# First window of a two-layer transformer kernel: query and key rotated apart, value product split around the transposes, load order changed

## The diff under test

SyncE loads the query's bias and the two rotation tables right behind the first weights; the second tile's rows, which came ahead of all weights, now come behind the second weights, and the biases of key and value after them. VectorE adds the bias to the query and rotates it, then does the same for the key, with one operation for each half in place of one for both; the value's bias is added last. TensorE takes the first half of the first tile's value product before the transposes of query and key and the second half after them; the second tile's query and key products come behind the first tile's scores. The weighing for the first job and the job itself move later. The two loads on ScalarE's queue share one semaphore.

```diff
@@ -297,12 +298,13 @@
                     sp.dma_start(urgent[n][:, at], part_source(part)[:, at]).then_inc(urgent_loaded[2 * n + half], 16)
                     if n == 0 and half == 0:
                         load_first(0)
-            load_first(1)
             weights.load(sp, 0)
-            weights.load(sp, 1)
-            sp.dma_start(bqkv[:].rearrange("p a b -> p (a b)"), dram["b_qkv0"].partition_broadcast(P)).then_inc(const_loaded, 16)
+            sp.dma_start(bqkv[:, 0], dram["b_qkv0"][0:D].partition_broadcast(P)).then_inc(const_loaded, 16)
             sp.dma_start(cos[:], dram["cos"]).then_inc(const_loaded, 16)
             sp.dma_start(sin[:], dram["sin"]).then_inc(const_loaded, 16)
+            weights.load(sp, 1)
+            load_first(1)
+            sp.dma_start(bqkv[:, 1:3].rearrange("p a b -> p (a b)"), dram["b_qkv0"][D:3 * D].partition_broadcast(P)).then_inc(bias_loaded, 16)
             weights.load(sp, 2)
...
+            def add_bias(w, p, n):
+                wait(dve, qkv_mm, 3 * w + n + 1)
+                if w == 0 and n == 0:
+                    dve.wait_ge(const_loaded, 48)
+                if w == 0 and n == 1:
+                    dve.wait_ge(bias_loaded, 16)
+                to = (qk[:, 0:D], qk[:, D:2 * D], v[:, p])[n]
+                dve.tensor_tensor(to, ps_mm[:, n % 2, :], bqkv[:, n, :], ALU.add).then_inc(qkv_out, 1)
+
+            def rotate_first(n):
+
+                heads, half = slice(8 * n, 8 * n + 8), slice(n * D, (n + 1) * D)
+                dve.wait_ge(qkv_out, n + 1)
+                dve.tensor_tensor(rot_h[:, heads, 0, :], qk_h[:, heads, 1, :],
+                                  sin[:, 0:DH // 2].unsqueeze(1).to_broadcast([P, 8, DH // 2]), ALU.mult).then_inc(rope_part, 1)
+                dve.tensor_tensor(rot_h[:, heads, 1, :], qk_h[:, heads, 0, :],
+                                  sin[:, DH // 2:DH].unsqueeze(1).to_broadcast([P, 8, DH // 2]), ALU.mult).then_inc(rope_part, 1)
+                dve.tensor_tensor(qkr[:, half].rearrange("p (h d) -> p h d", d=DH), qk[:, half].rearrange("p (h d) -> p h d", d=DH),
+                                  cos[:].unsqueeze(1).to_broadcast([P, 8, DH]), ALU.mult).then_inc(rope_part, 1)
+                dve.wait_ge(rope_part, 3 * (n + 1))
+                i = dve.tensor_tensor(qkr[:, half], qkr[:, half], rot[:, half], ALU.add)
+                if n == 1:
+                    i.then_inc(rope_done, 1)
+
+            def first_step():
+
+                add_bias(0, 0, 0)
+                rotate_first(0)
+                weights.rest_lo(dve, 0)
+                add_bias(0, 0, 1)
+                rotate_first(1)
+                split_rows(1, 1)
+                weights.rest_lo(dve, 1)
+                add_bias(0, 0, 2)
...
             def step(s_):
                 w1, p1, _ = back(s_, 1)
                 w2, p2, _ = back(s_, 2)
                 w3, p3, k3 = back(s_, 3)
+                if w1 == 0:
+                    first_step()
+                    return
+                if w2 == 0:
+                    maxima(w2)
+                    weights.rest_lo(dve, 2)
...
                 if s_ in REST_NEXT:
                     next_weights.rest_lo(dve, REST_NEXT[s_])
-                if live(w2, N):
-                    wait(dve, score_mm, w2 + 1)
-                    dve.tensor_reduce(negmax[:], ps_s[:].rearrange("p a (h k) -> p (a h) k", k=P), AX.X, ALU.max,
-                                      negate=True).then_inc(max_done, 1)
-                if s_ in WEIGH_AT:
+                if w2 == 0:
+                    probabilities(w2)
+                elif live(w2, N):
+                    maxima(w2)
+                if s_ in WEIGH_AT and w2 != 0:
                     weigh(WEIGH_AT[s_])
                 if live(w1, N):
-                    wait(dve, qkv_mm, 3 * w1 + 2)
-                    dve.tensor_tensor(qk[:, D:2 * D], ps_mm[:, 1, :], bqkv[:, 1, :], ALU.add).then_inc(qkv_out, 1)
+                    add_bias(w1, p1, 1)
                 for t, _ in stage0(s_):
                     normalise(t)
-                if live(w2, N):
-
-                    for i in range(2):
-                        heads = slice(4 * i, 4 * i + 4)
-                        wait(dve, exp_done, 2 * w2 + i + 1)
-                        dve.reciprocal(rsum[:, heads], sums[:, heads]).then_inc(rsum_done, 1)
-                        wait(dve, rsum_done, 2 * w2 + i + 1)
-                        dve.tensor_tensor(pr[:, heads], pr[:, heads], rsum[:, heads].unsqueeze(2).to_broadcast([P, 4, P]),
-                                          ALU.mult).then_inc(pr_done, 1)
+                if live(w2, N) and w2 > 0:
+                    probabilities(w2)
                 if live(w1, N):
...
-                    wait(dve, rope_part, 3 * w1 + 3)
+                    add_bias(w1, p1, 2)
+                    wait(dve, rope_part, 3 * w1 + 6)
                     dve.tensor_tensor(qkr[:], qkr[:], rot[:], ALU.add).then_inc(rope_done, 1)
-                    if w1 == 0:
-                        weights.rest_lo(dve, 1)
-                        weights.rest_lo(dve, 2)
+                if w2 == 0:
+                    weigh(WEIGH_AT[s_])
                 for t, w0 in stage0(s_)[:1]:
                     split_rows(t, w0)
+                if w3 == 0:
+                    finish_job(0)
...
@@ -681,14 +723,17 @@
                                 c == 0, c == C - 1)
                 mm.then_inc(qkv_mm, 1)
 
-            def project_first(n):
+            def project_first(n, chunks=range(C)):
 
                 pe.wait_ge(weights.loaded[n], 16)
-                for c in range(C):
+                if n == 2:
+                    pe.wait_ge(qkv_out, 1)
+                for c in chunks:
                     if n == 0:
                         pe.wait_ge(first_chunk, c + 1) if c < C - 1 else pe.wait_ge(affine_done, 1)
                     mm = pe.matmul(ps_mm[:, n % 2, :], hf_first[:, c, :], wqkv[n].raw[:, c, :], start=c == 0, stop=c == C - 1)
-                mm.then_inc(qkv_mm, 1)
+                if chunks[-1] == C - 1:
+                    mm.then_inc(qkv_mm, 1)
...
@@ -701,10 +746,6 @@
                 w1, p1, _ = back(s_, 1)
                 w2, p2, _ = back(s_, 2)
                 w3, p3, _ = back(s_, 3)
-                if w2 == 0:
-                    wait(pe, hl_done, AT0[w1])
-                    wait(pe, qkv_out, 3 * w1)
-                    project(w1, p1, 0)
                 if live(w2, N):
                     wait(pe, rope_done, w2 + 1)
                     wait(pe, prt_out, 2 * w2)
@@ -712,11 +753,13 @@
                         for c in range(C):
                             mm = pe.transpose(ps_t[:, i, c * P:(c + 1) * P], qkr[:, i * D + c * P:i * D + (c + 1) * P], common.ident[:])
                         mm.then_inc(qkt_mm, 1)
-                if w2 == 0:
-                    project(w1, p1, 1)
-                elif w1 == 0:
+                if w1 == 0:
                     project_first(0)
                     turn(1)
+                    project_first(1)
+                    project_first(2, range(C // 2))
+                elif w2 == 0:
+                    project_first(2, range(C // 2, C))
                 elif live(w1, N):
                     wait(pe, hl_done, AT0[w1])
                     wait(pe, qkv_out, 3 * w1)
@@ -731,14 +774,13 @@
                         at = slice(64 * (h % 2), 64 * (h % 2) + 64)
                         mm = pe.matmul(score(h), qkt[at, 0, h // 2, :], qkt[at, 1, h // 2, :], start=True, stop=True)
                     mm.then_inc(score_mm, 1)
-                if w1 == 0:
-                    project_first(1)
-                    pe.wait_ge(qkv_out, 1)
-                    project_first(2)
-                elif live(w1, N):
-                    if w2 > 0:
-                        wait(pe, gated_done, w1 - 2)
-                        project(w1, p1, 1)
+                if w2 == 0:
+                    wait(pe, hl_done, AT0[w1])
+                    wait(pe, qkv_out, 3 * w1)
+                    project(w1, p1, 0)
+                if live(w1, N) and w1 > 0:
+                    wait(pe, gated_done, w1 - 2)
+                    project(w1, p1, 1)
                     wait(pe, qkv_out, 3 * w1 + 1)
                     project(w1, p1, 2)
...
@@ -756,6 +798,7 @@
                     wait(pe, ol_done, w3 + 1)
                     wait(pe, gated_done, w3)
                     if w3 == 0:
+                        job(0)
...
-                if s_ in JOB_AT:
+                if s_ in JOB_AT and w2 != 0:
                     job(JOB_AT[s_])
```

More of the change, by code:

```diff
@@ L216, in window_attention @@
         const_loaded, const_set = s("const_loaded"), s("const_set")
+        bias_loaded = s("bias_loaded")
         x_loaded, xres_loaded, stored = ([s(f"{n}{i}") for i in range(2)] for n in ("x_loaded", "xres_loaded", "stored"))
@@ L225, in window_attention @@
             "oh_done", "ol_done", "out_mm", "gated_done", "xres_done", "x1_done"))
```

(43 more changed lines are left out.)

## What the kernel has to compute

```python
x = _rmsnorm(group_x, scale1)
x = x * (1 + sc_msa) + sh_msa
xw = x.reshape(B * nw, WIN, D)            # WIN = 128, D = 512
qkv = xw @ W_qkv + b_qkv
q, k, v = jnp.split(qkv, 3, axis=-1)
q = _rope(q.reshape(B * nw, WIN, H, DH))  # H = 8, DH = 64
k = _rope(k.reshape(B * nw, WIN, H, DH))
v = v.reshape(B * nw, WIN, H, DH)
scores = jnp.einsum('bqhd,bkhd->bhqk', q, k) / jnp.sqrt(jnp.float32(DH))
attn = jax.nn.softmax(scores, axis=-1)
o = jnp.einsum('bhqk,bkhd->bqhd', attn, v).reshape(B, L, D)
o = o @ W_out + b_out
x = res + g_msa * o
```

## The kernel as it stood

| what | value |
|---|---|
| median time of three runs | 1032.94 us (1032.7 to 1033.61) |
| the profiled execution's own time | 1030.33 us |
| its span on the slowest core (core 7) | 1028.4 us |
| spans of the eight cores | 1010.1 to 1028.4 us |
| TensorE busy | 998.1 us (97%) |
| VectorE busy | 643.3 us (63%) |
| ScalarE busy | 424.2 us (41%) |
| granted TensorE clock, mean, cores 0 to 5 | 0.993 to 0.996 |
| granted TensorE clock, mean, cores 6 and 7 | 0.966 and 0.967 |

### Profiler output for the unedited kernel

One profiled execution on the slowest core, in us unless ns is written; L12 is line 12 of the kernel. 1 busy time (PEld: TensorE's weight loads), 2 busy tenths in 40 slices (PEclk: granted clock), 3 DMA queues, 4 the chain that ended last, 5 costly groups with the idle time before them and its releaser, 6 DMA issues.

```text
span 1028.4 us, 13377 instructions; the slowest of 8 cores (1010.1 to 1028.4 us)
## 1 busy us (share of the span) xinstructions
PE 998.1 (97%) x5033; PEld 732.8 (71%) x5033; DVE 643.3 (63%) x945; ACT 424.2 (41%) x1003; POOL 281.7 (27%) x208
## 2 busy tenths in 40 slices
PE   5899999999999999999999999999999999999998
PEld 4578887787787888888888888887878644444343
DVE  2887876878774563324424335546989866576795
ACT  3353433465654431221222113233542466666674
POOL 0011001021201130202202111232240299988601
PEclk9888888999999999999999999999999999999998
DMA  8904011321223800300120051088776505210101
GB/s 254 274 11 133 32 51 42 113 66 52 73 83 77 261 17 4 94 20 11 52 61 11 13 147 66 1 163 191 154 148 161 116 1 105 50 41 1 53 1 41
DMA packets 44106, 83.44 MB, mean 81 GB/s; under 512 B 4330, under 2 KB 4798, under 8 KB 43843
## 3 DMA queue, kind: packets, MB, share of 16 engines
q1 hardware_dynamic: 41924, 78.48, 28.6%
q10 hardware_dynamic: 2118, 4.11, 1.9%
HBM read 58.84 MB, written 15.80 MB: 73 GB/s over the span
## 4 chain that ended last, share of the span: by engine, by line
PE 88%; DVE 4%; DMA 3%; SPq 2%; ACT 1%; issue 1%; DVEq 0%; ACTq 0%
PE psum L72 20%; PE psum L74 19%; PE psum L73 19%; PE psum L1712 7%; PE psum L1153 6%; PE psum L1733 6%; PE psum L1717 2%; PE psum L732 2%; PE psum L771 2%; DMA all_kst<-qkv_fl 2%; PE psum L713 2%; DMA win_wqkv_raw<-in_w_qkv 1%; PE psum L750 1%; PE psum L697 1%; ACT win_pr L428 1%
## 5 line engine op out<-in xcount | busy, mean ns | idle before, releaser
L1172 DVE TENSOR_REDUCE all_mx<-psum 128x1 f32<-128x512 f32 x256 | 161.7, 682 | 52.2 <-PE psum L1153 51.4
L1646 ACT ACTIVATE l_prob<-psum 128x512 f32<-128x512 f32 x256 | 130.9, 616 | 59.5 <-PE psum L1712 59.1
L979 DVE CAST ff_gh<-ff_g 128x512 fp32r<-128x512 f32 x64 | 34.9, 545 | 176.4 <-ACT ff_g L943 173.7
L943 ACT ACTIVATE ff_g<-psum,l_cols 128x512 f32<-128x512 f32 x64 | 44.1, 690 | 242.2 <-PE psum L74 242.2
L1625 POOL TENSOR_TENSOR l_acc<-l_acc,l_prob 128x2048 f32<-128x2048 f32 x27 | 126.4, 4681 | 7.7 <-ACT l_prob L1646 4.2
L72 PE MATMUL psum<-l_rows_hi,l_w_lo 128*128 128x512 f32 x208 | 82.6, 397 | 0.0
L73 PE MATMUL psum<-l_rows_lo,l_w_hi 128*128 128x512 f32 x208 | 81.3, 391 | 0.0
L74 PE MATMUL psum<-l_rows_hi,l_w_hi 128*128 128x512 f32 x208 | 81.3, 391 | 0.0
L72 PE MATMUL psum<-win_wqkv_hi,win_hl 128*128 128x512 f32 x180 | 78.0, 433 | 0.8 <-issue 0.8
L1153 PE MATMUL psum<-all_kst,all_qst 96*128 96x512 f32 x192 | 74.5, 407 | 2.3 <-DMA all_kst<-qkv_fl 1.3
L72 PE MATMUL psum<-ff_w_hi,ff_gl 128*128 128x512 f32 x192 | 75.7, 394 | 0.0
(11 more groups left out here) (231 smaller groups left out, 2135.4 us busy)
## 6 DMA issues: line engine op xcount, KB each, us to landing
ff_w_raw<-in_w_ff SPq DMA_DIRECT2D x5, 1024.0 KB, 17.7
win_xw<-in_x SPq DMA_DIRECT2D x16, 256.0 KB, 3.0
win_xres<-in_x SPq DMA_DIRECT2D x16, 256.0 KB, 2.9
x<-win_xo SPq DMA_DIRECT2D x16, 256.0 KB, 2.0
ff_xw<-x SPq DMA_DIRECT2D x16, 256.0 KB, 2.6
ff_xres<-x SPq DMA_DIRECT2D x16, 256.0 KB, 5.4
x<-ff_xo SPq DMA_DIRECT2D x16, 256.0 KB, 2.0
qkv_xw<-x SPq DMA_DIRECT2D x16, 256.0 KB, 5.7
```

What stands on the lines that cost most here:

```text
L943: act.activation(g[:, c_ % 2], ps_f[c_ % 2], ACT.Gelu_apprx_tanh, bias=cols[:, COL["b_ff1"] + c_:COL["b_ff1"] + c_ + 1]).then_inc(gelu_don ...
L979: dve.tensor_copy(gh[:, p], g[:, p]).then_inc(gh_done, 1)
L1172: dve.tensor_reduce(self.mx[:, p, col:col + 1], self.bank(at), AX.X, ALU.max).then_inc(self.done, 1)
L1646: act.activation(prob[:, kt % RING, h], ps_st[:, count(item, U, HG * kt + h) % BANKS, :], ACT.Exp).then_inc(exp_done, 1)
```

## A guess before measuring

DMA, ScalarE and VectorE chains bound the fill, then gapless TensorE from about 60 us keeps its delay. Second transposes +2.0, third tile's projection +1.1 and first job +1.3 sum to +4.4 us: 1,037 us, range 1,031.5 to 1,041.

## Measured

New time over old: 1.0058, so slower.

| | kernel before | changed kernel |
|---|---|---|
| median time | 1033.34 us (1032.70 to 1034.01) | 1039.24 us |
| ratio | | 1.0058 (95% interval 1.0044 to 1.0072) |
| profiled execution: its own time | 1030.33 us | 1039.24 us |
| span on its slowest core | 1028.4 us | 1037.4 us |

The account below looks back on a forecast made before the run.

Parts of the forecast that it names:

- The second tile's rows would land 8.2 us later and the first product start near 25.9: Fill: rows queue behind 2,368 KB at 287 KB/us, landing near 24.8; first product starts 5.9 us late, not at 19.97.
- After the idle time the first product would be 1.5 us slower: First product on TensorE, after idling some 7 us: 1.5 us added, ending near 31.1.
- The rotation would be done near 39.0 and the scores end at 43.6, where they ended before: First tile: VectorE's adds, rotations and weight rest end at 39.0; transposes, half value product and scores end at 43.6.
- Three split products behind the scores, then the second transposes at 56.3: After the first scores: split products 9.4 us, probability transposes, turn and value products 3.2; next transposes at 56.3, +2.0.
- The third tile's split would hold its projection about 2.0 us: Weighing (2.8 us) precedes the third tile's split; projection waits about 2.0, less 0.91 the scores no longer wait: +1.1.
- The first job adds 1.3 us where TensorE has no gap: First job's work, moved out of the fill into the gapless TensorE stretch, adds 1.3 us.
- Sum +4.4 us: Whole kernel: total predicted loss of 4.4 us, giving 1,037 us; chance of slower by over 0.2%: 0.70.
- The gain from the tables: Fill: the query's bias add loses its 7.80 us wait for the sine table, which held it to 26.59.
- The rival: Load queue does not hold its order, rows land early, fill 7.4 us earlier, 1,030 us; faster by over 0.2%: chance 0.13.

## Looking back

### Why the prediction was right in direction and short in size

The main cause of the loss is the second tile's rows, which the change loads behind 2.3 MB of weights and tables, while ScalarE still squares them before it makes the first tile's affine rows (scaled and shifted, the input of the first product). The times of cores that follow are medians over cores whose TensorE was granted the full clock in the first 200 us, apart from short falls to half. With that one load put back in front, cores of the changed kernel went from 1022.7 to 1015.0 us, the time of the kernel before. With the load left late but the affine rows made ahead of the squaring, they took 1016.5 us. The rest of the change nets nothing once the rows are early.

The measured loss was 5.9 us (1033.34 to 1039.24), the forecast 4.1 (1,037, range 1,031.5 to 1,041). Point by point:

- **The second tile's rows would land 8.2 us later and the first product start near 25.9.** Right: on the slowest core they landed at 24.96, 8.4 us later than on that of the kernel before, and the product began at 26.18. The queue kept its order on this core. The mean rate read from the trace before (287 KB/us) was good enough for it. On several other cores the rows came up to 3.3 us sooner; the median start over eight cores is 25.2.
- **After the idle time the first product would be 1.5 us slower.** Right in mechanism, too small: it took 6.27 us in place of 3.70, so 2.6 more, nearly all of it at a granted clock of 0.50. The forecast sized the term by one stretch of identity products (work whose result nobody reads) after an idle time, which had lost 1.5 us.
- **The rotation would be done near 39.0 and the scores end at 43.6, where they ended before.** The rotation came at 40.2, 1.2 us late, as the first product had ended late. The scores ended at 46.2. The step that missed: the second half of the value product was put at 2.1 us and took 3.45, at a granted clock of 0.50 behind a short idle of 1.83 us (3.0 to 3.6 on six cores, 2.3 on two where the clock did not fall). The prediction reckoned with one fall of the clock; the trace of the slowest core has three.
- **Three split products behind the scores, then the second transposes at 56.3.** They came at 58.84; the step of 12.6 us from the end of the scores was forecast as 12.7, so the delay was passed on whole.
- **The third tile's split would hold its projection about 2.0 us.** Right: 1.70 us. But the clock then fell to 0.50 a third time, and the twelve matmuls that take 3.1 us at 0.81 took until 66.5, 4.7 us. That fall came on three of the eight cores here, and on all eight when the kernel was run again at the full clock, where the wait was 2.53 us.
- **The first job adds 1.3 us where TensorE has no gap.** It took 1.23 us there. With the job's work alone put back, cores gained 2.4 us: the way from the second to the third tile's transposes took 4.4 us less, as this term, the wait for the split and the fall of the clock behind it are gone, while the second transposes came 2.3 us later, as their rotation waits again.
- **Sum +4.4 us.** At the third tile's transposes the profiled cores are 7.8 us apart (82.39 against 74.60). The missing 3.4 us are the clock: 1.1 more in the first product, 1.3 in the second half of the value product, 1.6 in the projection, less smaller terms that came out lower. At equal clock level whole cores lost 6.7 to 7.7 us. Between the third transposes and the end of the kernel the loss grew by about one more microsecond, which no single wait accounts for on every core.
- **The gain from the tables.** The bias add no longer waits 7.80 us for the sine table. With the rows early, this and the split rotation put the first transposes 3.3 us ahead of the kernel before. The products behind the scores, the job, the wait for the split and the fall of the clock behind it (on seven of eight cores with the rows early too) then give back 4.0 us. In the changed kernel the late rows take the front gain away, and the cost behind stays.
- **Why the late rows cost 7.7 us in the changed kernel and only 3.1 when they are moved alone in the kernel before.** This is shown in part. They delay the first transposes by 4.2 us in the one and by 2.9 in the other, where part of the delay falls into the wait for the table. In the kernel before it stays 2.9 us up to the third transposes. In the changed kernel it grows to 5.5 us by the second: on six of eight cores the second half of the value product took 2.9 to 3.4 us behind the late rows, and 1.9 with the rows early. The last 2.2 us, from 5.5 at the third transposes to 7.7 in the medians of the spans, were not traced; in the two profiled executions alone the spans were 4.3 us apart.
- **The rival** (the rows land as early as now, 7.4 us less, 1,030 us) did not happen. Its size can be checked, though: with the rows early cores took 7.7 us less than the changed kernel's. That made them equal to the kernel before and not 3 us faster, as costs that the forecast had left out, among them the fall of the clock behind the wait for the split, are there with the rows early too. The kernel's plain time was 1031.39 us then, against 1032.62 for the kernel before beside it.

What the forecast did not see at all is how far the plain time depends on the clock level of the first 200 us. Some pairs of cores are granted 0.81 of the full clock there, which costs a core some 14 us. In the runs of the result the changed kernel had such low pairs throughout, as the kernel before mostly has, and the 5.9 us are close to the loss at equal level. When it was run again on the chip of the experiments, all its cores stood high, and it took 1028.75 us against 1032.29 for the kernel before, though its cores took 7.6 us more than those of the kernel before at the same level. So it is luck in part that the plain time fell inside the forecast range: 1028.75 lies below it.

### What to carry to other kernels

When a load is moved behind another, look not for the engine that uses its data but for every instruction that stands behind that user in the same engine's list: here one `square` for the next tile stood ahead of the first tile's critical rows. If TensorE idles because of it, add the slower products that follow (2.6 us here behind the long wait), and ask again at each later wait: short waits of 1.7 and 1.8 us were followed by products that took 1.2 to 1.6 us longer on the slowest core. A wait that a change removes may have been hiding another delay, so a load that may come late at no cost in the old order may not in the new one. And before two kernels' times are compared, compare cores that were granted the same clock.

### What the runs showed of the hardware

- **Half clock after short rests.** On core 1 of the changed kernel, idle stretches of 1.83 and 1.70 us were followed by a granted clock of 0.50 for some 3 us each. The length of the rest alone does not decide it: on core 4 of the same execution TensorE idled 2.19 us at the same place, and the clock stayed at 0.81. The granted clock in the profile does not always show a slow stretch: in the kernel before with the second tile's rows loaded late, core 7's first product took 6.44 us, where others take 3.67, while the stretch from 25 to 30 us is listed at 1.00.

```profile
25.00:30.00 5.00, 5.00 (x7) 1.90 (x7) 0.49 (x1) 2.26 (x3) 0.00 (x0) 1.00 0.87 257
```

- **A level of 0.81, by pairs of cores.** In the kernel before, core 7 stood at 0.81 from about 25 to 190 us and core 0 at 1.00 all along; TensorE was as busy after 200 us, at 1.00. These are core 7 at 90 and at 200 us, then core 0 at 90 us:

```profile
90.00:150.00 60.00, 60.00 (x338) 48.83 (x339) 47.11 (x77) 23.02 (x81) 5.94 (x9) 0.81 0.12 40
200.00:210.00 10.00, 10.00 (x74) 8.13 (x74) 8.05 (x12) 6.37 (x12) 0.74 (x2) 1.00 0.29 100
90.00:150.00 60.00, 59.30 (x364) 46.03 (x363) 49.15 (x83) 25.91 (x97) 7.92 (x12) 1.00 0.14 46
```

The Trainium skill, in "TensorE: Matmul & The Clock Gate", section "Seeing it yourself", tells of a peak-current limiter at 13/16 (0.81) of the clock that takes a whole die once three of its cores run dense matmuls and holds while the load lasts. The value agrees. The scope and the duration do not: here one pair of a die stood low beside a pair at 1.00, and the level ended while the load went on. The measurement decides.
- **How often it came.** On the chip of the experiments, core spans at the low level were 80 of 224 and 56 of 142 for the kernel before, 26 of 68 with the rows early and 18 of 72 with the affine rows first, but 0 of 72 for the changed kernel, 2 of 74 with the job put back, 1 of 69 for the kernel before with late rows, and 6 of 76 with TensorE kept busy. In these runs the kernels whose first products come late were nearly free of it. In the first runs of the changed kernel it was 32 of 36, so this is an observation and no rule, and its cause was not tried.
